# Cross-attention loop: score banks filled with minus the row maximum, low-query products on 64 rows, bf16 weights copied by VectorE, three low parts of four on GpSimd

## The diff under test

- ScalarE fills each score bank with minus the maximum (a copy of a 128x256 tile, read four times) before the products; these then accumulate from the start, without a start flag. The 65th row is gone. One wide product in each bank ahead of the loop puts the banks in accumulating state.
- The high-key x low-query products have 64 rows, and two of them, on rows 0 to 63 and 64 to 127, follow one another. For this the tile order within a head is changed, the low queries are copied to both row halves, and each transfer of keys to k2 is two of half the size.
- ScalarE takes one exponential, to float32; VectorE copies it to bf16 for the high part.
- The low part is subtracted by GpSimd in slots 0, 1 and 2 of each four and by VectorE in slot 3. In the last pair VectorE does all, as before.
- Minus the maximum is made by a product with a broadcast to 128 rows, and two 128x256 copies on VectorE take it from PSUM.
- In TensorE's order the product for the maximum, and that for minus the maximum, move ahead of the low product of the slot before.

```diff
--- before.py
+++ after.py
@@ -145,6 +145,16 @@
     return 16 * times * (len(SHARED) if k % RING in SHARED else 1)
 
 
+def tile_of(g, i):
+
+    return 16 * (g // 4) + 8 * (i // 2) + 2 * (g % 4) + i % 2
+
+
+def lows(p, s):
+
+    return p * (SLOTS // 4) + s // 4 + 1
+
+
 def wait(eng, sem, value):
 
     if isinstance(value, int) and value <= 0:
@@ -192,7 +202,8 @@
         k1_at = top[0]
         k1 = cut(L).bitcast(BF16).rearrange("p (j l) -> p j l", j=2)
         k2_at = top[0]
-        k2 = cut(L).bitcast(BF16).rearrange("p (j l) -> p j l", j=2)
+        k2 = cut(L // 2).bitcast(BF16).rearrange("p (j l) -> p j l", j=2)
+        minus_max = cut(L // 2)[:, 0:2 * T].rearrange("p (j s) -> p j s", j=2)
         p_f = cut(2048).rearrange("p (b n) -> p b n", b=2)
         p_hi = cut(1024).bitcast(BF16).rearrange("p (b n) -> p b n", b=2)
         p_lo = cut(1024).bitcast(BF16).rearrange("p (b n) -> p b n", b=2)
@@ -330,16 +341,17 @@
         ld_out = sem("ld_out")
         dve_step = sem("dve_step")
         fill_done = sem("fill_done")
+        bits_set = sem("bits_set")
         x_added, colsum_mm, centred = (sem(n) for n in ("x_added", "colsum_mm", "centred"))
         ln_var, ln_std, ln_xn, ln_tr, ln_T = (sem(n) for n in ("ln_var", "ln_std", "ln_xn", "ln_tr", "ln_T"))
         rot_done, kr_done, vhi_done, vlo_done, krT_done, kthi_done, ktlo_done = (
             sem(n) for n in ("rot_done", "kr_done", "vhi_done", "vlo_done", "krT_done", "kthi_done", "ktlo_done"))
-        ones_done, wkr_split = sem("ones_done"), sem("wkr_split")
+        wkr_split = sem("wkr_split")
         b_mm, b_copied, a_mm, a_copied, q_mm, qhi_done, qlo_done = (
             sem(n) for n in ("b_mm", "b_copied", "a_mm", "a_copied", "q_mm", "qhi_done", "qlo_done"))
-        s_scores, s_phi, s_pf, s_hi, s_pv, s_out = (
-            sem(n) for n in ("s_scores", "s_phi", "s_pf", "s_hi", "s_pv", "s_out"))
-        s_plo = [sem(n) for n in ("s_plo_even", "s_plo_odd")]
+        s_scores, s_fill, s_pf, s_phi, s_hi, s_pv, s_out = (
+            sem(n) for n in ("s_scores", "s_fill", "s_pf", "s_phi", "s_hi", "s_pv", "s_out"))
+        s_plo = [sem(n) for n in ("s_plo_0", "s_plo_1", "s_plo_2", "s_plo_3")]
         s_kmm, s_khi, s_kfree, s_mmm, s_mfree = (sem(n) for n in ("s_kmm", "s_khi", "s_kfree", "s_mmm", "s_mfree"))
         s_mx, s_negm, s_tmm, s_bias, s_rsum = (sem(n) for n in ("s_mx", "s_negm", "s_tmm", "s_bias", "s_rsum"))
         k_copied = [[sem(f"k_copied{j}{half}") for half in range(2)] for j in range(2)]
@@ -407,12 +419,14 @@
                     wait_apart(sp, s_scores, (q - 1) * SLOTS + HALF * j + HALF // 2 * (half + 1), sp_passed)
                     sp.dma_start(k1[0:R, j, c], k_hi[src, c]).then_inc(k_copied[j][half], 16)
                     sp.dma_start(k1[R:2 * R, j, c], k_lo[src, c]).then_inc(k_copied[j][half], 16)
-                    sp.dma_start(k2[0:R, j, c], k_hi[src, c]).then_inc(k_copied[j][half], 16)
+                    for n in range(2):
+                        quarter = slice(c.start + L // 4 * n, c.start + L // 4 * (n + 1))
+                        sp.dma_start(k2[R * n:R * n + R, j, L // 4 * half:L // 4 * (half + 1)], k_hi[src, quarter]).then_inc(k_copied[j][half], 16)
 
                 def queries_of(j):
                     wait_apart(sp, s_scores, (q - 1) * SLOTS + HALF * (j + 1), sp_passed)
                     src = slice(R * j, R * j + R)
-                    for to, of in ((q1[0:R], q_hi), (q1[R:2 * R], q_hi), (q2[0:R], q_lo)):
+                    for to, of in ((q1[0:R], q_hi), (q1[R:2 * R], q_hi), (q2[0:R], q_lo), (q2[R:2 * R], q_lo)):
                         sp.dma_start(to[:, j, :], of[src, bass.ds(q, 1), :].rearrange("p a s -> p (a s)")).then_inc(q_copied[j], 16)
                 keys_of(0, 0)
                 queries_of(0)
@@ -538,9 +552,9 @@
 
             def low_part(p, s):
 
-                wait_apart(pool, s_pf, p * SLOTS + s + 1, pool_passed)
+                wait_apart(pool, s_phi, p * SLOTS + s + 1, pool_passed)
                 wait_apart(pool, s_pv, p * SLOTS + s - 1, pool_passed)
-                nc.gpsimd.tensor_tensor(p_lo[:, s % 2, :], p_f[:, s % 2, :], p_hi[:, s % 2, :], ALU.subtract).then_inc(s_plo[0], 1)
+                nc.gpsimd.tensor_tensor(p_lo[:, s % 2, :], p_f[:, s % 2, :], p_hi[:, s % 2, :], ALU.subtract).then_inc(s_plo[s % 4], 1)
             pool.wait_ge(qhi_done, 1)
             bring(0)
             pool.wait_ge(kr_done, 4)
@@ -550,9 +564,6 @@
                 nc.gpsimd.tensor_tensor(vx[:, t, K + 1:VW], ctx_in[:, t, :], vx[:, t, 0:K], ALU.subtract).then_inc(vlo_done, 1)
             pool.wait_ge(vlo_done, 4)
             pool.wait_ge(qmax_copied, 3)
-            one2 = float(np.array([0x3F803F80], np.uint32).view(np.float32)[0])
-            nc.gpsimd.memset(arena[R:R + 1, k2_at:k2_at + L], one2).then_inc(ones_done, 1)
-            pool.wait_ge(ones_done, 1)
 
             def normalise(h):
@@ -563,8 +574,8 @@
             bring(1)
 
             def body(p, after=True):
-                for s in range(0, SLOTS, 2):
-                    if not (isinstance(p, int) and p == NPAIR - 1):
+                for s in range(SLOTS):
+                    if s % 4 < 3 and not (isinstance(p, int) and p == NPAIR - 1):
                         low_part(p, s)
                     if s == 0 and not (isinstance(p, int) and p == 0):
                         normalise(p * 2 - 1)
@@ -637,19 +648,34 @@
 
                 act.wait_ge(s_kmm, q * CHUNKS + c + 1)
                 if c % (CHUNKS // 2) == 0:
-                    wait(act, k_copied[0][c // (CHUNKS // 2)], q * 48)
-                    wait(act, k_copied[1][c // (CHUNKS // 2)], q * 48)
+                    wait(act, k_copied[0][c // (CHUNKS // 2)], q * 64)
+                    wait(act, k_copied[1][c // (CHUNKS // 2)], q * 64)
                 nc.scalar.copy(k_hi[:, 512 * c:512 * c + 512], psO[1][:, :]).then_inc(s_khi, 1)
+
+            def fill(p, s):
+
+                if s >= SLOTS:
+                    p, s = p + 1, s - SLOTS
+                j = s // HALF
+                wait(act, s_pf, p * SLOTS + s - 1)
+                if s % HALF == 0:
+                    act.wait_ge(s_bias, p * 2 + j + 1)
+                nc.scalar.copy(psS[s % 2][:, :].rearrange("p (i s) -> p i s", i=GROUP),
+                               minus_max[:, j, :].unsqueeze(1).to_broadcast([P, GROUP, T])).then_inc(s_fill, 1)
 
             def body(p, todo):
                 for s in range(SLOTS):
                     t = p * SLOTS + s
                     act.wait_ge(s_scores, t + 1)
-                    wait(act, s_hi, t - 1)
-                    wait(act, s_plo[s % 2], p * HALF + s // 2)
-                    nc.scalar.activation(p_hi[:, s % 2, :], psS[s % 2][:, :], ACT.Exp).then_inc(s_phi, 1)
+                    wait(act, s_phi, t - 1)
+                    wait(act, s_plo[(s - 2) % 4], lows(p, s - 2))
                     for part in parts_of(todo, s):
                         nc.scalar.activation(p_f[:, s % 2, part], psS[s % 2][:, part], ACT.Exp).then_inc(s_pf, 1)
+                    if s < BIAS_SLOT:
+                        fill(p, s + 2)
+                    elif s == SLOTS - 1 and todo is not LAST:
+                        fill(p, SLOTS)
+                        fill(p, SLOTS + 1)
                     for d, c in todo[s][2]:
                         keys_high(p + d, c)
             for what, n in ACT_BEFORE:
@@ -668,6 +694,9 @@
                     keys_high(0, n)
                 else:
                     query(what, n)
+            act.wait_ge(bits_set, 1)
+            fill(0, 0)
+            fill(0, 1)
             body(0, ENTRY)
             with act.Fori(1, NPAIR - 2) as p:
                 body(p, STEADY)
@@ -859,7 +888,8 @@
 
                 wait(dve, s_scores, q * SLOTS)
                 dve.wait_ge(s_tmm, q + 1)
-                nc.vector.tensor_copy(q2[R:R + 1, :, :], psO[1][R:R + 1, :].rearrange("p (j s) -> p j s", j=2)).then_inc(s_bias, 1)
+                for j in range(2):
+                    nc.vector.tensor_copy(minus_max[:, j, :], psO[1][:, T * j:T * j + T]).then_inc(s_bias, 1)
 
             def head_out(p, j):
@@ -881,13 +911,17 @@
                     lead = 1 if todo is ENTRY else 0
                     if s == BIAS_SLOT and todo is not LAST:
                         bias_rows(p + 1)
+                    wait(dve, s_hi, t - 1)
+                    for i, part in enumerate(parts_of(todo, s)):
+                        dve.wait_ge(s_pf, t + i + 1)
+                        nc.vector.tensor_copy(p_hi[:, s % 2, part], p_f[:, s % 2, part]).then_inc(s_phi, 1)
                     for d, m in maxima[:lead]:
                         maximum(p + d, m)
-                    if s % 2 or todo is LAST:
+                    if s % 4 == 3 or todo is LAST:
                         wait(dve, s_pv, t - 1)
                         for i, part in enumerate(parts_of(todo, s)):
-                            dve.wait_ge(s_pf, t + i + 1)
```

(56 more changed lines are left out.)

## What the kernel has to compute

```python
B, S, L = (2, 256, 256)                    # the inputs here: 1 x 256 queries, 4096 context rows
DIM_Q, H, K, D_C, D_CQ, R = (512, 16, 128, 128, 384, 64)
q_hk = (hidden_q @ Wq.T).reshape(b, s, H, K)
q_big = jnp.einsum('bshk,hkq->bshq', q_hk, w_kc_q)
kv_rope = kv_c * cos[None] + _rotate_half(kv_c) * sin[None]
q_r = jnp.einsum('bshq,hqr->bhsr', q_big, W_qr)
k_r = jnp.einsum('bld,hdr->bhlr', kv_rope, W_kr)
scores = jnp.einsum('bhsr,bhlr->bhsl', q_r, k_r)
attn = jax.nn.softmax(scores, axis=-1)
ctx_c = jnp.einsum('bhsl,bld->bhsd', attn, kv_rope)
ctx_lat = jnp.einsum('bhsd,hkd->bshk', ctx_c, w_kc_kv)
out = ctx_lat.reshape(b, s, H * K) @ Wo.T
...
x = x + _L0_xattn_ref(_layernorm(x, axis=-1), ctx_512, ...)
x = x + _L0_attn_ref(_layernorm(x, axis=-1), ...)
x = x + _L0_ffn_ref(_layernorm(x, axis=-1), ...)
```

## The kernel as it stood

| engine | busy us | share of the span |
|---|---|---|
| TensorE, products | 616.7 | 96% |
| TensorE, weight loads | 466.4 | 72% |
| VectorE | 379.8 | 59% |
| ScalarE | 363.2 | 56% |
| GpSimd | 178.8 | 28% |

### One profiled run, no edit

One profiled execution on the slowest core, in us unless ns is written; L12 is line 12 of the kernel. 1 busy time (PEld: TensorE's weight loads), 2 busy tenths in 40 slices (PEclk: granted clock), 3 DMA queues, 4 the chain that ended last, 5 costly groups with the idle time before them and its releaser, 6 DMA issues.

```text
span 644.8 us, 15168 instructions
## 1 busy us (share of the span) xinstructions
PE 616.7 (96%) x5987; PEld 466.4 (72%) x6040; DVE 379.8 (59%) x572; ACT 363.2 (56%) x497; POOL 178.8 (28%) x146
## 2 busy tenths in 40 slices
PE   8999898999999999999999999999999999999977
PEld 5976666777777777777777777899656797654443
DVE  5878587866767767677676776655214665601000
ACT  3542765777676677667677677688112875411000
POOL 0270335353453443444444334300000331000000
PEclk8999999999999999999999999999999999999999
DMA  8944884223423422521521620600899306499996
GB/s 338 419 184 86 233 308 98 57 57 73 82 51 64 93 49 54 105 49 41 118 49 29 129 51 18 144 2 3 333 425 367 131 1 230 152 400 416 416 418 253
DMA packets 25913, 105.14 MB, mean 163 GB/s; under 512 B 3985, under 2 KB 7825, under 8 KB 21137
## 3 DMA queue, kind: packets, MB, share of 16 engines
q1 hardware_dynamic: 25872, 104.57, 50.5%
HBM read 77.29 MB, written 0.52 MB: 121 GB/s over the span
## 4 chain that ended last, share of the span: by engine, by line
PE 84%; DVE 5%; issue 4%; ACT 3%; DMA 3%; SPq 0%; POOL 0%; DVEq 0%; ACTq 0%
PE psO L1230 9%; PE psO L1241 8%; PE psO L1231 8%; PE psS L1217 8%; PE psS L1218 8%; PE psM L1189 5%; PE psO L1309 4%; PE psS L1532 3%; PE psO L1174 3%; DMA arena<-w_ends 3%; PE psS L1152 3%; DVE arena L851 2%; PE psO L1175 2%; PE psO L1144 2%; PE psS L1134 2%
## 5 line engine op out<-in xcount | busy, mean ns | idle before, releaser
L851 DVE TENSOR_REDUCE arena<-psM 128x2 f32<-128x1024 f32 x121 | 147.8, 1222 | 67.3 <-PE psM L1189 67.0
L650 ACT ACTIVATE arena<-psS 128x1024 bf16<-128x1024 f32 x128 | 131.4, 1026 | 87.5 <-PE psS L1218 85.4
L543 POOL TENSOR_TENSOR arena<-arena 128x1024 bf16<-128x1024 f32 x56 | 120.8, 2157 | 190.2 <-ACT arena L652 166.8
L1230 PE MATMUL psO<-arena 128*128 128x129 bf16 x1024 | 132.8, 220 | 0.3 <-DVE arena L869 0.3
L1231 PE MATMUL psO<-arena 128*128 128x128 bf16 x1024 | 132.4, 220 | 0.0
L652 ACT ACTIVATE arena<-psS 128x1024 f32<-128x1024 f32 x129 | 130.9, 1015 | 0.0
L1217 PE MATMUL psS<-arena 128*128 128x256 bf16 x512 | 120.5, 273 | 0.9 <-DVE arena L862 0.9
L1218 PE MATMUL psS<-arena 65*128 65x256 bf16 x512 | 120.8, 273 | 0.0
L1230 PEld LDWEIGHTS psO<-arena 128*128 128x128 bf16 x1024 | 99.2, 98 | 18.8 <-issue 11.2
L1231 PEld LDWEIGHTS psO<-arena 128*128 128x128 bf16 x1024 | 99.4, 97 | 6.7
L890 DVE TENSOR_TENSOR arena<-arena 128x1024 bf16<-128x1024 f32 (+1 forms) x73 | 88.1, 1208 | 15.4 <-ACT arena L652 15.3
(11 more groups left out here) (218 smaller groups left out, 709.9 us busy)
## 6 DMA issues: line engine op xcount, KB each, us to landing
arena<-arena SPq DMA_DIRECT2D x96, 256.0 KB, 3.7
arena<-w_exp SPq DMA_DIRECT2D x22, 1024.0 KB, 17.8
arena<-w_exp SPq DMA_DIRECT2D x25, 512.0 KB, 16.1
arena<-w_block SPq DMA_DIRECT2D x12, 768.0 KB, 11.5
arena<-w_pair SPq DMA_DIRECT2D x7, 1088.0 KB, 18.3
arena<-w_o SPq DMA_DIRECT2D x1, 4096.0 KB, 20.3
arena<-w_ends SPq DMA_DIRECT2D x2, 1536.0 KB, 18.7
arena<-ctx SPq DMA_DIRECT2D x4, 512.0 KB, 13.1
```

What stands on the lines that cost most here:

```text
L543: nc.gpsimd.tensor_tensor(p_lo[:, s % 2, :], p_f[:, s % 2, :], p_hi[:, s % 2, :], ALU.subtract).then_inc(s_plo[0], 1)
L650: nc.scalar.activation(p_hi[:, s % 2, :], psS[s % 2][:, :], ACT.Exp).then_inc(s_phi, 1)
L851: nc.vector.reduce_max(maxes[:, :, st, c], maxima_bank(q, m)[:, :].rearrange("p (j n) -> p j n", j=2), AX.X).then_inc(s_mfree, 1)
L1230: mm(psC[:, st, :], ph, vx[:, GROUP * g + i, 0:CW], start=g == 0 and i == 0 and st == 0, stop=False, skip_group_check=True)
```

## Forecast, written ahead of the run

VectorE and GpSimd taking turns, 2.90 us a slot above TensorE's 2.75, were to bound the loop. Of 28 us, 9 return over 112 slots, plus the last pair's 3.5; near -11 with 2 back for seeding gives 638 us, between 620 and 662.

## Timing with the edit

The kernel now needs 8.0% more time.

The changed kernel takes 699.47 us (median of 4 runs, 698.08 to 702.34) against 647.06 us for the kernel before in the same runs: a ratio of 1.0804, with a 95% interval of 1.0779 to 1.0829. It is 8% slower. The profiled execution spans 696.3 us.

The account below looks back on a forecast made before the run.

Parts of the forecast that it names:

- TensorE was the limit: In the loop TensorE is busy 48.55 of each 50 us; pairing low-query products on two row halves shortens its work.
- Two of four low-query products vanish: In each slot's scores on TensorE, paired products share one product's time, saving 0.22 us a slot, 28 us in all.
- The last pair, where VectorE forms all low parts, gains its full 3.5 us: In the last pair of heads, without GpSimd's low parts, the whole TensorE saving of 3.5 us is kept.
- ScalarE stays even: On ScalarE one exponential goes out and one fill of equal size comes in, so its load is unchanged.
- The copy takes 0.69 us when undisturbed: VectorE's 1024-wide copy takes about 0.69 us, 0.6 of it unoverlapped, and such operations exclude GpSimd's.
- the row that was offered for the hold: Timeline evidence: VectorE's pair at 17.52 took 1.94 us, against 1.29 at 11.56, held until GpSimd ended at 18.11.
- Taken in turn: VectorE's and GpSimd's mutually exclusive operations, with handovers and imperfect fit, take 11.6 us per four slots, 2.90 a slot.
- The other side: Strongest slower case: copy, GpSimd's low part and next copy strictly in sequence, 3.18 us a slot, about 668 us; slower overall 0.33.
- VectorE has simply too much work: Experiments' theory 2: VectorE's amount of work sets the time; about 768 us with the longer copy, 795 with all low parts.

## Review

### Why the prediction was wrong: the hold came on top of VectorE's other work

The forecast was 638 us, a little faster than before; the changed kernel took 699.5 us. The main cause of the 8% is that VectorE's fast float32-to-bf16 copy and GpSimd's low part exclude one another, and that the copy stands in the middle of VectorE's queue, which by now has no room for a wait. With the copy replaced by an operation of the same length (0.68 us) that GpSimd doesn't hold up, done on half the columns with the other half left out, and nothing else changed, the kernel took 660.7 us in place of 699.5: 38.8 us. With the fast copy back and GpSimd's low parts cut to 64 of 1024 columns it took 650.2 us, a further 10.5 us. About 3 of these are stretches of lower TensorE clock that the one run had and the other hadn't; the rest I read as GpSimd's duration in the chain from one exponential to the next but one in the same buffer, which no run shows by itself. With a finished head's copy moved behind the weights' copy as well it took 640.6 us, 9.6 us less again. That kernel, with most columns of three low parts in four left out, is 1.0% faster than the one before. So the loss of 51 us (against 648.2 us for the kernel before in the same runs as these) is 38.8 + 10.5 + 9.6 less a gain of 7.6 us, which is what the paired products and the new order leave when those three are out of the way. The order of the head's copy wasn't changed in the kernel before, so whether the 9.6 us are a loss of the change alone isn't shown.

*TensorE was the limit, and pairing the 64-row products takes work off it.* Right. The four paired products take 0.23 us, half of four at 0.11.

*Two of four low-query products vanish, 0.22 us a slot, 28 us in all.* Right in kind, too large. The scores of a slot went from 0.89 to 0.76 us, 0.13 us, which is 17 us if all 128 slots give it. I had priced the products alone. The load of the first 64-row weights stood still for 0.21 us behind the 128-row ones in each of the 28 slots from 200 to 300 us, and some 0.1 us of that shows in the products' starts. The interleaved order of before, 128 rows and 65 rows in turn, had no such break. The change back costs about as much where no other 64-row product follows, as in the last pair: 0.32 us from the first 64-row product to the next 128-row one, for 0.22 of products. The Trainium skill, "TensorEngine Tiling (Array Packing)", section "Key Properties", says that changing the tiling mode drains TensorE; the trace agrees, with about 0.1 us a change.

*The last pair, where VectorE forms all low parts, gains its full 3.5 us.* Wrong: from the copy of head 14's context to that of head 16's it took 37.55 us, against 35.99 before, so 1.6 us more. With the changes of row count on both sides the scores of a slot took 0.86 us there and not 0.67, and TensorE, busy all the time before, waited for VectorE's copies now and then.

*ScalarE stays even.* Nearly: a fill takes 1017 ns and the exponential that it replaces took 1026. Its busy time still went from 363.2 to 379.3 us, since the two exponentials overlapped (starts 0.92 us apart) more than an exponential and a fill do (1.05). ScalarE wasn't the limit either way.

*The copy takes 0.69 us when undisturbed, and GpSimd and it exclude one another.* Right, both: 0.69 us where nothing stood in its way, and 1.45 to 1.98 us where a low part was running in the middle of the loop. But the row that was offered for the hold was of something else: two float32 operations with two inputs each, at their ordinary length (1.29 us for two of 512 columns), and not a fast copy. That such operations are held too the changed kernel shows with VectorE's own low part, 1.22 us alone and 2.96 at 463.04 us, where GpSimd's ran until 464.93; that the copy would be was a guess from them, and a right one. The Trainium skill, "SBUF — State Buffer", section "Who interferes with whom", says that a VectorE operation in a two-port mode and a GpSimd operation block each other for the whole instruction, and that `tensor_reduce` never contends on this chip. The trace agrees on both: no copy did its work inside a low part, and the copy written as a maximum over an axis of length one took 1213 ns on average beside GpSimd, as long as the maxima read from PSUM do.

*Taken in turn, copies, low parts and the rest need 2.8 to 2.9 us a slot (2.90 in the forecast), and that becomes the limit.* This is the step that failed. It added up the time of the operations that exclude one another, as if they could be packed end to end, with everything else alongside. But VectorE takes its queue in order. What it needs in a pair of heads is, by starts: 16 copies at 0.6 us, 16 maxima at 1.14, 4 low parts at 1.14, 8 low parts of keys at 0.6 and some 2.4 for the ends of heads and the new maximum, about 40 us, or 2.5 us a slot. That alone would have fitted. On top come the holds, the copy's mean of 1471 ns in the loop less 0.69, which is 0.78 us a slot: GpSimd starts its low part only when the copy is done, often later (0.82 us for TensorE's product that frees the buffer, 1.06 us for a normalisation), so that VectorE gets through its maximum and is back at the next copy with GpSimd still in mid-operation. And on top of these VectorE stands still for about 0.3 us a slot, at the ends of heads and while the keys and the maximum of the next pair change hands. 2.5 + 0.8 + 0.3 is the 3.58 us that a slot took in the middle of the loop (57.3 us for 16), against 3.08 before.

*The other side, copy and low part in strict alternation, 3.18 us a slot and 668 us.* The right mechanism, less than half the size (20 us more than before, where 52 were measured). It had the hold and left out the standstills, and it took the average slot of before (2.98 us, the last pair with it) for a slot in the middle of the loop (3.08 us). Strict alternation was the rule and not the worst case: in three pairs in the middle GpSimd formed 36 low parts, and 33 copies were held. Each low part waits for the copy before it, and VectorE is back at the next copy before it ends.

*VectorE has simply too much work* was a rival for the experiments, and it doesn't explain the loss: with the work unchanged, 49 us went. But it isn't idle talk. With all low parts moved to VectorE no copy was held any more, and the kernel took 726.1 us, 27 us longer than with three of four on GpSimd. With the copy written as a maximum over an axis of length one on all columns, never held and 1.21 us long, it took 695.4 us, 4 us less than with the fast, held one: the longer work, and in a small part a lower TensorE clock (0.971 against 0.993), ate nearly all that the hold gave back.

At 0.13 us a slot TensorE's pairing would be worth 17 us, and the best of these kernels shows 7.6. Its trace tells where most of the rest is. A pair in the middle takes 47.18 us at full clock, against 49.35 before: 0.136 us a slot, the full rate of the 17 us. But two stretches of 3.4 us at 1.2 GHz fell into its loop, and a pair with one took 1.4 us longer; the last pair took 36.34 us against 35.99, where the rate would give 2.1 less; and the first head was out at 101.25 us in place of 97.68, where the rate would give 1 us earlier. Together these are the 9 to 10 us that are missing. What stays open is how the late start splits up: the first scores came 2.8 us later (70.87 us in place of 68.04), behind the seeding and the first fills, and the rest wasn't followed up.

### What to carry to other kernels

Two engines that exclude one another are not a pool of time: find the operation of each that waits, and look at what stands behind it in the same in-order queue, since the hold is added to that whole queue and not only to the operation. When work moves onto an engine, add up that engine's queue per iteration from start to start, with its holds and with its standstills at the present stage ends, before asking whether the old limit still holds. A fast mode of an operation can be worse than its slow one: where a partner engine runs most of the time, a form that the partner doesn't hold costs a fixed 1.2 us here, and the fast one 0.69 us plus whatever is left of the partner's 2.13. Here the two came out nearly even, 695.4 and 699.5 us, so such a form is worth a run and is no gain by itself.

### What the runs showed of the hardware

A maximum over an axis of length one is a float32-to-bf16 copy that GpSimd doesn't hold up: 1213 ns for 128x1024 and 679 ns for 128x512 beside running low parts, where the plain copy took 1471 ns on average in the same part of the loop and 0.69 us undisturbed.

Paired 64-row products halve their time (four in 0.23 us), but the change from 128-row to 64-row products costs about 0.1 us and the change back about as much. So two pairs behind four 128-row products give back 0.13 us and not 0.22 where other 64-row products follow, and 0.03 us where none do.
